# K's factors ahead of the first tables, gate and up weights in half-size transfers: a fused long convolution and quantized SwiGLU kernel on eight cores

## The chip, the cores and the metric

The kernel runs on all 8 cores of one Trainium2 chip, each with its own 16 of the 128 channels and its own copy of the program. The metric is device microseconds of the slowest core, as the median of several runs. The names of the engines are those of the profile: PE is TensorE's matmul side, PEld its weight loads, DVE is VectorE, ACT is ScalarE, POOL is GpSimd, SP is SyncE, which here only issues DMAs.

## What is computed

x has 32 batches, 128 channels and 2048 positions. Per channel a state-space layer gives a convolution kernel K of 2048 taps, and x is convolved with it; then each sequence of 2048 values goes through a quantized feed-forward block, and x is added:

```python
K = 2.0 * einsum('hn,hnl->hl', Ct, exp(dtA[:, :, None] * arange(L))).real    # 64 complex modes
y = irfft(rfft(x, 2L) * rfft(K, 2L))[..., :L] + x * D[:, None]               # causal convolution
y = y * (arange(L) < length)                                                 # a mask per batch
xb = y.astype(bfloat16)
qg, sg = dynamic_quant(xb, inv_gate);  qu, su = dynamic_quant(xb, inv_up)    # scale: row maximum / 127
inter = silu(qg @ w_gate.T * sg * s_wgate) * (qu @ w_up.T * su * s_wup)      # 2048 -> 1024
inter = clip(inter, -10, 10).astype(bfloat16)
qi, si = dynamic_quant(inter, inv_inter)
out = x + qi @ w_down.T * si * s_wdown                                       # 1024 -> 2048
```

## The kernel before

A core's 16 channels go in 4 groups of 4 (g or m from 0 to 3); with 32 batches that is 128 rows for the feed-forward block. The convolution is not done by FFT. The 2048 positions are cut into 16 blocks of 128. Within a super-block of 256 positions the first 256 taps of K act directly (`within`, L1568 and L1571, with `tab_t` or `d_last` as the table of taps). From one super-block to the next the 64 modes are carried as states: `states` (L1533) makes them with the table `tab_b`, `double` (L1545) carries them on, one call per step, and `from_states` (L1581) brings them back with the table `tab_c`. The operands are split into a high and a low f16 part: ACT makes the high part, DVE or POOL the low part.

The order of the work is written out by hand, one list of calls for each engine; semaphores tie them. What matters for the change:

**The head, 20 to 33 us.** DVE multiplies the powers of the modes into the table `d_of[0]` (`d_products`, L1129, and a sum, L1173), in two halves of two channels. ACT copies each half to f16 (`high_c_half`, L715), DVE makes its low part (`low_c`, L1135), and PE turns two channels into `tab_b` (`turn_b`, L1505, in `mm_ps`). DVE also makes K's factors `zt_f` (L1181 to L1183, "over_a"), PE multiplies them (L1745, 16 small f32 products, in `y_ps`), DVE adds D to the first tap (L1198, `k_fixed`), ACT and DVE split K in two (ACT L852, `k_hi`; DVE L1201, `k_lo`), SP writes it to DRAM (L459, `kpad`), and when that has landed (`k_out`) SP loads the shifted tables of taps (`load_t`, L414) and group 2 of x. On POOL's queue the rest of the weights waits for `k_out` as well. `keep_warm` (L1715) is products whose result nobody reads. `spread` on PE and ACT (L1726 or L1732, and ACT L800) brings the rows of scales to all partitions.

**The weights.** POOL issues all of them, since they are cast from f32 to bf16 on the way: gate (`wg`) in 4 transfers and up (`wu`) in 4, of four blocks of 128 rows each (`load_w`, L508), and down (`wd`) in 5 (`load_wd`, L512). Two transfers of gate start in the first 10 us, and the other six and all of up right after the wait for `k_out`; `wd` shares its room with early tables and is issued between 67 and 82 us. PE waits for `wg_in` and `wu_in` in front of every fourth block, and for all of `wd` at `down(0, 0)` (L1705).

**The middle, 80 to 120 us.** PE multiplies group 0 by the up weights in `up_both` (L1656: 16 blocks, two products each), with three calls of `double` for group 2 between its blocks. DVE's list there holds the low parts of group 2's states (`low_states`, L1141), the scaling and row maxima of group 1 (`scaled` L1263, `largest` L1270, `scale` L1276 and L1279), and the end of group 0's up path (`up` L1299, `inner` L1308 and L1312, `largest_inner` L1318). POOL rounds group 1's second operand (`rounded_up`, L649) when `scale(1, 1)` is done, and PE's `turn_q(1, 1)` (L1617) waits for it.

**The gate products of group 0** (`gate_up(0, 0)`, L1640) follow `states(1)`, then `turn_q(0, 0)`, which waits for ACT's rounding (`rounded_first`, L760).

Two lines of the code set what the rest of the weights waits for, on POOL:

```python
pool.wait_ge(k_out, 16)
load_w(0, 8)
```

## Time and profile before

| | |
|---|---|
| three runs, slowest core | 199.51, 200.43, 201.79 us; median 200.43 |
| the profiled execution | 200.29 us |
| its span on the slowest core (core 1) | 198.7 us |
| span of the eight cores | 195.2 to 198.7 us |
| PE busy on core 1 | 178.8 us (90%) |
| DVE, ACT, POOL busy | 140.2, 91.9, 83.0 us |
| DMA moved | 28.11 MB, 16 engines |

The span runs from the first to the last instruction of a core; the execution's own time is 1.59 us longer than the longest span. A row of a timeline gives start, busy time, engine, line, operation, output and inputs, shape and count; a bracket at its end is the idle time of the engine ahead of it and what ended that. A row can group several instructions in sequence, and the end of a matmul is modelled, so a row's busy time holds some 0.16 us beyond the last start. Lines are those of the kernel before. All rows are of core 1 where nothing else is said.

### The profile page before, as it was taken

What the parts mean: (1) busy time and instruction counts of PE and PEld (TensorE: products, weight loads), DVE (VectorE), ACT (ScalarE), POOL (GpSimd) and SP (SyncE); (2) the same over time, 40 slices, a digit from 0 to 9 for tenths busy, and PEclk for the clock granted to TensorE, in tenths of its full rate; (3) what the DMA queues carried; (4) which work ended last, traced back from release to release, by engine and by line L of the source; (5) the groups of instructions that cost most, each with busy time, mean ns of one, the idle gap of its engine ahead of it and who ended that gap; (6) DMA issues with size and microseconds to landing.
All of it is one profiled execution on the core that took longest, in us unless ns stands there. A gap on an engine that the chain in (4) does not pass through costs nothing.

```text
span 198.7 us, 3592 instructions; the slowest of 8 cores (195.2 to 198.7 us)
## 1 busy us (share of the span) xinstructions
PE 178.8 (90%) x1368; PEld 102.9 (52%) x1368; DVE 140.2 (71%) x295; ACT 91.9 (46%) x169; POOL 83.0 (42%) x105
## 2 busy tenths in 40 slices
PE   0999889968978999989879999999999999999990
PEld 0344176446654468935556674656744545544550
DVE  6999997986696333296993979786299946158552
ACT  2399965543766538224678445543502164320200
POOL 7639507102980791794059752100000170050871
PEclk9999999999996999999999999999999999999999
DMA  2999964999999999999999992113802574000244
GB/s 60 207 104 194 206 198 73 150 132 223 207 151 201 145 193 141 143 201 204 193 190 188 161 224 75 56 53 107 208 7 106 125 236 170 0 2 3 106 160 157
DMA packets 14695, 28.11 MB, mean 141 GB/s; under 512 B 1724, under 2 KB 4044, under 8 KB 14422
## 3 DMA queue, kind: packets, MB, share of 16 engines
q0 software_dynamic: 5328, 12.58, 41.4%
q1 hardware_dynamic: 9350, 15.29, 28.0%
q8 instruction: 11, 0.18, 0.4%
q14 instruction: 6, 0.05, 0.1%
HBM read 36.24 MB, written 4.22 MB: 204 GB/s over the span
## 4 chain that ended last, share of the span: by engine, by line
PE 62%; DVE 24%; issue 5%; ACT 5%; DMA 1%
PE mm_ps L1640 10%; PE y_ps L1640 7%; PE mm_ps L1705 6%; PE y_ps L1568 5%; DVE amax L1270 4%; PE y_ps L1581 4%; PE s_ps L1533 4%; PE y_ps L1705 3%; PE s_ps L1705 3%; DVE xs L1263 3%; PE s_ps L1640 3%; PE mm_ps L1505 3%; PE tp_ps L1617 3%; PE y_ps L1571 2%; PE s_ps L1545 2%
## 5 line engine op out<-in xcount | busy, mean ns | idle before, releaser
L649 POOL TENSOR_SCALAR xs<-xs,rs 128x2048 f32<-128x2048 f32 x4 | 7.9, 1970 | 47.8 <-DVE rs L1279 47.8
L1263 DVE TENSOR_TENSOR xs<-tp_ps,inv_gu 128x1024 f32<-128x1024 bf16 x16 | 18.7, 1217 | 12.2 <-PE tp_ps L1598 12.2
L1640 PE MATMUL y_ps<-wu,qT 128*128 128x512 bf16 x96 | 22.0, 379 | 0.0
L1640 PE MATMUL mm_ps<-wg,qT 128*128 128x512 bf16 x96 | 21.4, 379 | 0.0
L1270 DVE TENSOR_REDUCE amax<-xs 128x1 f32<-128x2048 f32 x8 | 18.2, 2277 | 0.0
L771 ACT ACTIVATE qT<-tp_ps 128x1024 bf16<-128x1024 int16 x14 | 13.8, 1020 | 6.7 <-PE tp_ps L1617 6.6
L644 POOL TENSOR_TENSOR q_gate<-q_gate,sw_u 128x512 f32<-128x512 f32 x8 | 10.0, 1276 | 15.1 <-ACT q_gate L778 15.1
L748 ACT ACTIVATE y<-y_ps 128x512 bf16<-128x512 f32 x16 | 9.4, 599 | 14.5 <-PE y_ps L1581 14.5
L1705 PE MATMUL mm_ps<-wd,tab_t 128*128 128x512 bf16 (+1 forms) x72 | 16.0, 367 | 0.0
L737 ACT ACTIVATE xst<-s_ps,sign 128x128 f16<-128x128 f32 x21 | 7.7, 365 | 15.6 <-PE s_ps L1545 13.0
L1640 PEld LDWEIGHTS mm_ps<-wg,qT 128*128 128x128 bf16 x96 | 9.3, 98 | 10.6
L1141 DVE SCALAR_TENSOR_TENSOR xst<-s_ps,sign,xst 128x128 f16<-128x128 f32 x21 | 7.2, 345 | 9.8 <-ACT xst L737 9.8
L1640 PEld LDWEIGHTS y_ps<-wu,qT 128*128 128x128 bf16 x96 | 9.0, 97 | 9.7
L1545 PEld LDWEIGHTS s_ps<-xst,lam 128*128 128x128 f16 x216 | 7.1, 96 | 10.5 <-issue 9.9
L754 ACT ACTIVATE xs<-xs,rs 128x2048 f32<-128x2048 f32 x3 | 6.0, 2004 | 12.8 <-DVE rs L1279 12.8
L1726 PE MATMUL tp_ps<-wd,pick 10*128 10x512 f32 x8 | 7.4, 1072 | 4.8 <-DMA wd<-s_down 4.8
L1545 PE MATMUL s_ps<-xst,lam 128*128 128x32 f16 x216 | 8.1, 176 | 3.6 <-DVE xst L1141 3.4
L1581 PE MATMUL y_ps<-xst,tab_c 128*128 128x224 f16 x72 | 8.6, 259 | 1.9 <-issue 1.9
L1705 PEld LDWEIGHTS mm_ps<-wd,tab_t 128*128 128x128 bf16 x72 | 6.8, 98 | 6.7 <-DMA wd<-w_down 0.3
L778 ACT ACTIVATE q_gate<-q_gate 128x512 f32<-128x512 f32 x8 | 5.0, 631 | 10.4 <-DVE q_gate L1287 10.3
L1640 PE MATMUL s_ps<-wg,qT 128*128 128x512 bf16 x32 | 9.2, 435 | 0.3 <-issue 0.3
L613 POOL TENSOR_TENSOR wd<-z_room 128x1024 f32<-128x1024 f32 x2 | 3.8, 1924 | 12.6 <-DVE wd L1155 12.6
(250 smaller groups left out, 402.2 us busy)
## 6 DMA issues: line engine op xcount, KB each, us to landing
wg<-w_gate POOLq DMA_DIRECT2D x4, 1024.0 KB, 19.5
wu<-w_up POOLq DMA_DIRECT2D x4, 1024.0 KB, 43.3
wd<-w_down POOLq DMA_DIRECT2D x3, 1024.0 KB, 25.8
inv_gu<-x_tok SPq DMA_DIRECT2D x2, 1024.0 KB, 9.8
x_stage<-x_conv SPq DMA_DIRECT2D x7, 256.0 KB, 10.8
out<-inv_gu SPq DMA_DIRECT2D x7, 256.0 KB, 2.4
qT<-x_conv SPq DMA_DIRECT2D x4, 256.0 KB, 9.4
tab_t<-kpad SPq DMA_DIRECT2D x2, 512.0 KB, 9.7
```

Source lines behind the costliest of these rows:

```text
L644: pool.tensor_tensor(out=gate, in0=gate, in1=sw_u[:, part], op=ALU.mult).then_inc(weighed, 1)
L649: pool.tensor_scalar(xs[:, 1, :], xs[:, 1, :], rs[:, 1:2], ROUND, ALU.mult, ALU.add).then_inc(t_ready[1], 1)
L748: act.activation(y[:, :, c, :], y_ps[:, c % 2, :].rearrange("p (i b) -> p i b", b=B), ACT.Copy, scale=1.0 / KSCALE).then_inc(y_ready, 1)
L771: act.activation(qT[:, n // 2, 8 * (n % 2):8 * (n % 2) + 8, :].rearrange("p k t -> p (k t)"), qT_ps[i][n].bitcast(I16), ACT.Copy).then_inc ...
L1263: last = dve.tensor_tensor(out=xs[:, g, part], in0=tp_ps[:, half, :], in1=inv_gu[:, g, part], op=ALU.mult)
L1270: dve.tensor_reduce(amax[:, g:g + 1], xs[:, g, :], axis=AX.X, op=ALU.max, apply_absolute_value=True).then_inc(amax_ready, 1)
L1533: last = pe.matmul(s_of[g][:, c, 0:SCOLS].rearrange("p (k b) -> p k b", b=B), tab_b[:, c, w, P * odd:P * odd + P], blocks(u_of[g][:, c, v, ...
L1545: last = pe.matmul(s_of[g][:, c, B * n + B:B * n + 2 * B], lam_of[g][:, w, c, :, :].rearrange("p f n -> p (f n)"), xst_of[g][:, v, c, B * ...
L1568: pe.matmul(y_ps[:, s, :], tab_t_g[:, c, 0:P, w], u[:, c, v, :], start=(w == 0 and v == 0), stop=False, skip_group_check=True)
L1581: last = pe.matmul(blocks(y_ps[:, s, :], 2 + odd, STATES), tab_c[:, c, w, P * odd:P * odd + P], xst[:, v, c, :].rearrange("p (k b) -> p k ...
L1640: last = pe.matmul(gu_ps[m][n], qT[:, g, k, :], w[:, k, 512 * half:512 * half + 512], start=(k == 0), stop=(k == NB - 1))
L1705: last = pe.matmul(dn_ps[m][n][:, 0:width], qiT_of[m % 2][:, k, :], wd[:, k, first:first + width], start=(k == 0), stop=(k == KIN - 1))
```

## The change

It has five parts.

1. On DVE, K's three factor instructions go ahead of all of `d_products`; the addition of D and the low part of K go between the two halves; `low_c` of the second half moves behind one `low_part`.
2. On ACT, `k_hi` moves ahead of the second `high_c_half`; one of the five `spread` copies stands ahead of `k_hi`, one between the two, and three behind the second `high_c_half`, ahead of `high_b(0, 0)`.
3. On PE, K's products go ahead of the first `turn_b` and of `keep_warm`, which has 2 products there in place of 4. Three products whose result nobody reads are added between `states(1)` and `turn_q(0, 0)`, behind a wait for all copies of `spread`.
4. Gate and up weights are loaded in 16 transfers of two blocks each; PE waits for 32 in place of 16.
5. In `up_both` the three calls of `double` stand behind blocks 4, 9 and 14 in place of 3, 7 and 11, and DVE's `up(0, 0)` and `up(0, 1)` move ahead by a step each.

```diff
             def load_w(g, k, count=4):
                 w, src, landed = ((wg, w_gate, wg_in), (wu, w_up, wu_in))[g]
-                pool.dma_start(w[:, k:k + count, :], src[k:k + count, :, :].rearrange("k p n -> p k n")
-                               ).then_inc(landed[k // 4], 16)
+                for at in range(k, k + count, 2):
+                    pool.dma_start(w[:, at:at + 2, :], src[at:at + 2, :, :].rearrange("k p n -> p k n")
+                                   ).then_inc(landed[k // 4], 16)
...
             high_c_half(0, 0, d0_ready, c0_hi)
-            spread(3)
-            high_c_half(0, 1, d0_ready, c0_hi)
-            spread(2)
-            high_b(0, 0)
+            spread(1)
             act.wait_ge(k_fixed, 1)
             act.activation(k_st[:, :, :, 0], k_ps[0:NC_F, :].rearrange("p (h c) -> p h c", c=NC_E),
                            ACT.Copy).then_inc(k_hi, 1)
+            spread(1)
+            high_c_half(0, 1, d0_ready, c0_hi)
+            spread(3)
+            high_b(0, 0)
             high_b(0, 1)
...
-            first, second = slice(0, CPG // 2), slice(CPG // 2, CPG)
-            for n, hs in enumerate((first, second)):
-                after(d_products(d_of[0][:, hs], d_part[0][:, hs], hs))
-                dve.tensor_tensor(out=d_of[0][:, hs], in0=d_of[0][:, hs], in1=d_part[0][:, hs],
-                                  op=ALU.add).then_inc(d0_ready[n], 1)
-            low_c((c0_hi, 1), 0, first, c0_lo)
-
...
             dve.tensor_tensor(out=zt_f, in0=zt_f, in1=f_t, op=ALU.add).then_inc(f_ready, 1)
-            low_c((c0_hi, 2), 0, second, c0_lo)
+            first, second = slice(0, CPG // 2), slice(CPG // 2, CPG)
+
+            def d0_sum(n, hs, products):
+                after(products)
+                dve.tensor_tensor(out=d_of[0][:, hs], in0=d_of[0][:, hs], in1=d_part[0][:, hs],
+                                  op=ALU.add).then_inc(d0_ready[n], 1)
+
+            d0_sum(0, first, d_products(d_of[0][:, first], d_part[0][:, first], first))
+            made = d_products(d_of[0][:, second], d_part[0][:, second], second)
+            dve.wait_ge(drow_scaled, 1)
+            dve.wait_ge(k_done, 1)
+            at_0 = k_ps[0:1, :].rearrange("p (h c) -> p h c", c=NC_E)[:, :, 0]
+            dve.tensor_tensor(out=at_0, in0=at_0, in1=drow, op=ALU.add).then_inc(k_fixed, 1)
+            low_c((c0_hi, 1), 0, first, c0_lo)
+            d0_sum(1, second, made)
+            dve.wait_ge(k_hi, 1)
+            dve.tensor_tensor(out=k_st[:, :, :, 1], in0=k_ps[0:NC_F, :].rearrange("p (h c) -> p h c", c=NC_E),
+                              in1=k_st[:, :, :, 0],
+                              op=ALU.subtract).then_inc(k_lo, 1)
...
             low_part(0, 0)
+            low_c((c0_hi, 2), 0, second, c0_lo)
             low_part(0, 1)
...
             low_states(2, 3)
+            up(0, 0)
             low_states(2, 4)
-            up(0, 0)
             up(0, 1)
+            low_states(2, 5)
             inner(0, 0)
-            low_states(2, 5)
             largest_inner(0, 0)
...
             spread(0, ROWS)
-            pe.wait_ge(u_hi, 1)
-            pe.wait_ge(id_ready, 1)
-            keep_warm(4)
-            turn_b(0, 0, 2)
             pe.wait_ge(f_ready, 1)
             pe.wait_ge(z_ready, 1)
...
             last.then_inc(k_done, 1)
+            pe.wait_ge(u_hi, 1)
+            pe.wait_ge(id_ready, 1)
+            keep_warm(2)
+            turn_b(0, 0, 2)
             turn_b(0, 2, 4)
...
             states(1)
+            pe.wait_ge(spread_out, SPREADS)
+            for _ in range(3):
+                pe.matmul(s_flat[:, 0:512], ident16[:, :], u0[:, 0, 0, :], start=True, stop=True, skip_group_check=True)
             turn_q(0, 0)
...
-            up_both(0, {3: (2, 1), 7: (2, 2), 11: (2, 3)})
+            up_both(0, {4: (2, 1), 9: (2, 2), 14: (2, 3)})
```

DVE at the head, before, from the products of the second half on (the first half's products and sum stand ahead of them): L1129 is `d_products`, L1173 the sum, L1135 `low_c`, L1181 to L1183 K's factors, L1190 `low_part`, L1198 the addition of D, L1149 `low_b`, L1201 the low part of K.

```order
L1129 TENSOR_TENSOR wd<-z_room 128x512 x2
L1173 TENSOR_TENSOR wd<-wd 128x512
L1135 TENSOR_TENSOR tab_c<-wd,tab_c 128x2x256
L1181 TENSOR_TENSOR xs<-z_room,xs 128x256
L1182 TENSOR_TENSOR xs<-z_room,xs 128x256
L1183 TENSOR_TENSOR xs<-xs 128x256
L1135 TENSOR_TENSOR tab_c<-wd,tab_c 128x2x256
L1190 TENSOR_TENSOR u<-x_stage,u 128x512 x2
L1198 TENSOR_TENSOR y_ps<-y_ps,xs 1x16
L1149 TENSOR_TENSOR tab_b<-mm_ps,tab_b 128x2x256
L1201 TENSOR_TENSOR q_gate<-y_ps,q_gate 16x256
```

The same place now, from the first of K's factors on (L1176 to L1178; L1131 is `d_products`, L1183 the sum, L1191 the addition of D, L1137 `low_c`, L1195 the low part of K, L1203 `low_part`).

```order
L1176 TENSOR_TENSOR xs<-z_room,xs 128x256
L1177 TENSOR_TENSOR xs<-z_room,xs 128x256
L1178 TENSOR_TENSOR xs<-xs 128x256
L1131 TENSOR_TENSOR wd<-z_room 128x512 x2
L1183 TENSOR_TENSOR wd<-wd 128x512
L1131 TENSOR_TENSOR wd<-z_room 128x512 x2
L1191 TENSOR_TENSOR y_ps<-y_ps,xs 1x16
L1137 TENSOR_TENSOR tab_c<-wd,tab_c 128x2x256
L1183 TENSOR_TENSOR wd<-wd 128x512
L1195 TENSOR_TENSOR q_gate<-y_ps,q_gate 16x256
L1203 TENSOR_TENSOR u<-x_stage,u 128x512
L1137 TENSOR_TENSOR tab_c<-wd,tab_c 128x2x256
```

Ahead of the first `low_c` stand now the three factors and the addition of D, and no longer the second half's sum; the low part of K stands ahead of both `low_part` and of the second `low_c`.

PE at the head, before, from the end of the first `spread` on: L1726 is `spread`, L1715 `keep_warm`, L1505 `turn_b`, L1745 K, L1533 `states`.

```order
L1726 MATMUL s_ps<-wd,pick 128x512 x2
L1715 MATMUL y_ps<-u,ident 128x512 x4
L1505 MATMUL mm_ps<-xst,tab_c 128x128 x12
L1745 MATMUL y_ps<-z_room,xs 16x16 x16
L1505 MATMUL mm_ps<-xst,tab_c 128x128 x12
L1715 MATMUL y_ps<-u,ident 128x512 x2
L1533 MATMUL s_ps<-u,tab_b 128x224 x24
```

And now (L1732 `spread`, L1747 K, L1721 `keep_warm`, L1511 `turn_b`, L1539 `states`):

```order
L1732 MATMUL s_ps<-wd,pick 128x512 x2
L1747 MATMUL y_ps<-z_room,xs 16x16 x16
L1721 MATMUL y_ps<-u,ident 128x512 x2
L1511 MATMUL mm_ps<-xst,tab_c 128x128 x24
L1721 MATMUL y_ps<-u,ident 128x512 x2
L1539 MATMUL s_ps<-u,tab_b 128x224 x24
```

K has left the place between the two halves of `turn_b` and follows the `spread` products directly.

DVE beside `up_both`, before, from the last `scaled` of group 1 on: L1263 is `scaled`, L1141 `low_states`, L1299 `up`, L1308 and L1312 `inner`, L1318 and L1322 `largest_inner`.

```order
L1263 TENSOR_TENSOR xs<-tp_ps,inv_gu 128x1024 x2
L1141 SCALAR_TENSOR_TENSOR xst<-s_ps,sign,xst 128x4x32 x2
L1299 SCALAR_TENSOR_TENSOR q_gate<-y_ps,sc,q_gate 128x512 x2
L1308 TENSOR_SCALAR q_gate<-q_gate 128x512
L1312 TENSOR_TENSOR q_gate<-q_gate,inv_i 128x512
L1141 SCALAR_TENSOR_TENSOR xst<-s_ps,sign,xst 128x4x32
L1318 TENSOR_REDUCE amax_i<-q_gate 128x1
```

And now (L1269 `scaled`, L1143 `low_states`, L1305 `up`, L1314 and L1318 `inner`, L1324 `largest_inner`):

```order
L1269 TENSOR_TENSOR xs<-tp_ps,inv_gu 128x1024 x2
L1143 SCALAR_TENSOR_TENSOR xst<-s_ps,sign,xst 128x4x32
L1305 SCALAR_TENSOR_TENSOR q_gate<-y_ps,sc,q_gate 128x512
L1143 SCALAR_TENSOR_TENSOR xst<-s_ps,sign,xst 128x4x32
L1305 SCALAR_TENSOR_TENSOR q_gate<-y_ps,sc,q_gate 128x512
L1143 SCALAR_TENSOR_TENSOR xst<-s_ps,sign,xst 128x4x32
L1314 TENSOR_SCALAR q_gate<-q_gate 128x512
L1318 TENSOR_TENSOR q_gate<-q_gate,inv_i 128x512
L1324 TENSOR_REDUCE amax_i<-q_gate 128x1
```

The two `up` stand one `low_states` earlier each, and the third `low_states` stands ahead of `inner`.

## Rows read from the trace of the kernel before

**Rows 1.** The cores: microseconds from first to last instruction, mean granted clock.

```profile
core 1: 198.7 us, clock 0.989
...
core 4: 198.4 us, clock 0.998
```

**Rows 2.** Timeline of PE on core 4, waits for weights.

```profile
89.77 1.90 PE L1656 MATMUL y_ps<-wu,qT 128*128 128x512 bf16 x8 [1.60 <-DMA wu<-w_up]
...
120.20 0.39 PE L1705 MATMUL mm_ps<-wd,tab_t 128*128 128x512 bf16 x1 [1.99 <-DMA wd<-w_down]
```

**Rows 3.** Timeline of PE on core 0, the same wait at `down(0, 0)`.

```profile
118.18 0.39 PE L1705 MATMUL mm_ps<-wd,tab_t 128*128 128x512 bf16 x1 [1.62 <-DMA wd<-w_down]
```

**Rows 4.** Timeline of PE on core 1, 43 to 61 us.

```profile
45.28 0.54 PE L1581 MATMUL y_ps<-xst,tab_c 128*128 128x224 f16 x4 [1.92 <-issue]
...
58.99 0.62 PE L1617 MATMUL y_ps<-ident,xs 128*128 128x128 bf16 x8 [1.07 <-ACT xs L760]
```

**Rows 5.** Busy time by stretch, cores 0 and 1; last columns PEclk, DMA share, GB/s.

```profile
61.00:64.50 3.50, 3.44 (x38) 1.90 (x38) 1.36 (x3) 1.71 (x5) 2.63 (x2) 1.00 1.07 188
...
61.00:64.50 3.50, 3.50 (x19) 1.46 (x20) 1.82 (x4) 2.00 (x3) 0.00 (x0) 0.53 1.09 199
```

**Rows 6.** Busy time by stretch, 28 to 31 us, of cores 0 and 4.

```profile
28.00:31.00 3.00, 3.00 (x25) 2.42 (x24) 2.93 (x7) 2.24 (x5) 0.00 (x0) 1.00 0.06 5
...
28.00:31.00 3.00, 3.00 (x20) 2.20 (x19) 2.93 (x7) 2.52 (x6) 0.00 (x0) 1.00 0.34 107
```

**Rows 7.** Timelines of SP and POOL on core 1, K's way out and the weights.

```profile
29.29 0.34 SPq L459 DMA_DIRECT2D kpad<-q_gate  x1
...
31.21 1.57 POOL L508 DMA_DIRECT2D wg<-w_gate  x2 [8.45 <-DMA kpad<-q_gate]
...
48.35 3.81 POOL L613 TENSOR_TENSOR wd<-z_room 128x1024 f32<-128x1024 f32 x2 [12.60 <-DVE wd L1155]
```

**Rows 8.** Timeline of SP on core 4, the same place.

```profile
28.60 0.34 SPq L459 DMA_DIRECT2D kpad<-q_gate  x1
30.83 0.38 SPq L414 DMA_DIRECT2D tab_t<-kpad  x1
```

**Rows 9.** Timeline of DVE on core 1, the head.

```profile
23.93 0.69 DVE L1173 TENSOR_TENSOR wd<-wd 128x512 f32<-128x512 f32 x1
24.54 0.69 DVE L1135 TENSOR_TENSOR tab_c<-wd,tab_c 128x512 f16<-128x512 f32 x1
25.14 0.42 DVE L1181 TENSOR_TENSOR xs<-z_room,xs 128x256 f32<-128x256 f32 x1
...
26.27 0.69 DVE L1135 TENSOR_TENSOR tab_c<-wd,tab_c 128x512 f16<-128x512 f32 x1
...
28.76 0.43 DVE L1201 TENSOR_TENSOR q_gate<-y_ps,q_gate 16x256 f16<-16x256 f32 x1
```

**Rows 10.** Timeline of PE on core 1, the head.

```profile
25.37 1.44 PE L1505 MATMUL mm_ps<-xst,tab_c 128*128 128x128 f16 x12 [1.37 <-DVE tab_c L1135]
...
28.96 1.06 PE L1715 MATMUL y_ps<-u,ident 128*128 128x512 f16 x2
...
32.44 0.81 PE L1715 MATMUL y_ps<-u,ident 128*128 128x512 f16 x3
```

**Rows 11.** Instructions of L512, POOL's issues of `wd`: nanoseconds min/median/max.

```profile
L512 POOL DMA_DIRECT2D wd<-w_down x5: 568/721/772, 70.8 to 82.3; - x5
```

**Rows 12.** Timelines of DVE, POOL and PE on core 1, 92 to 104 us.

```profile
92.55 0.35 DVE L1141 SCALAR_TENSOR_TENSOR xst<-s_ps,sign,xst 128x128 f16<-128x128 f32 x1 [1.04 <-ACT xst L737]
93.67 1.48 DVE L1299 SCALAR_TENSOR_TENSOR q_gate<-y_ps,sc,q_gate 128x512 bf16<-128x512 f32 x2 [0.77 <-PE y_ps L1656]
...
98.86 2.28 DVE L1270 TENSOR_REDUCE amax<-xs 128x1 f32<-128x2048 f32 x1
...
101.63 1.97 POOL L649 TENSOR_SCALAR xs<-xs,rs 128x2048 f32<-128x2048 f32 x1 [9.99 <-DVE rs L1279]
...
103.70 1.05 PE L1617 MATMUL tp_ps<-ident,xs 128*128 128x128 bf16 x16 [1.00 <-issue]
```

More of the change, by code:

```diff
@@ L1193, in _ @@
             low_part(0, 0)
+            low_c((c0_hi, 2), 0, second, c0_lo)
             low_part(0, 1)
-            dve.wait_ge(drow_scaled, 1)
-            dve.wait_ge(k_done, 1)
-            at_0 = k_ps[0:1, :].rearrange("p (h c) -> p h c", c=NC_E)[:, :, 0]
-            dve.tensor_tensor(out=at_0, in0=at_0, in1=drow, op=ALU.add).then_inc(k_fixed, 1)
             low_b(0, 0)
-            dve.wait_ge(k_hi, 1)
-            dve.tensor_tensor(out=k_st[:, :, :, 1], in0=k_ps[0:NC_F, :].rearrange("p (h c) -> p h c", c=NC_E),
-                              in1=k_st[:, :, :, 0],
-                              op=ALU.subtract).then_inc(k_lo, 1)
             low_part(0, 2)
@@ L1638, in gate_up @@
                     if m == 0 and n == 0 and k % 4 == 0:
-                        pe.wait_ge(wg_in[k // 4], 16)
+                        pe.wait_ge(wg_in[k // 4], 32)
                     last = pe.matmul(gu_ps[m][n], qT[:, g, k, :],
@@ L1651, in up_both @@
                     if k % 4 == 0:
-                        pe.wait_ge(wu_in[k // 4], 16)
+                        pe.wait_ge(wu_in[k // 4], 32)
                     if k % (NB // 2) == 0:
```

## The prediction

> **What bounds the kernel now.** I began with the spans of the cores, since the slowest one is the metric. Two cores stand out, core 1 with 198.7 us and core 4 with 198.4 [rows 1], and the timelines of PE on both say why, each in its own way.
>
> Core 4 waits for weights: 1.60 us for the last quarter of `wu` and 1.99 us for `wd`, until 120.20 [rows 2]. What comes behind that point takes 198.4 - 120.2 = 78.2 us. The reader is to see that DMA sets the end there: from `down(0, 0)` on PE has little idle time left, so a core's span is about 78.2 us plus the later of two times, PE's own arrival there and the landing of `wd`. Core 0 waits at the same place, 1.62 us until 118.18 [rows 3], so its PE arrived at 118.18 - 1.62 = 116.6. That is my number for a core that nothing disturbed.
>
> Core 1 is late by its own path. It arrives at 198.7 - 78.2 = 120.5, 3.9 later. 1.92 of that is one stall inside `from_states`, put down to "issue" [rows 4]. The other part is the clock: between 61 and 64.5 us core 1 was granted 0.53 and ran 19 products, where core 0 at 1.00 ran 38 [rows 5], so it lost 3.5 x 0.47 = 1.6 us at the lower level of 1.2 GHz. PE had sat idle for 1.07 us shortly before, waiting for ACT [rows 4].
>
> Then I looked at where DMA itself lies idle, since it is full elsewhere (share 1.07 and 1.09 [rows 5]). Between 28 and 31 us its share is 0.06 on core 0 and 0.34 on core 4 [rows 6]: POOL waits 8.45 us for K's way to DRAM before it issues the rest of the weights [rows 7]. This hole is what the change can fill.
>
> **K ahead.** Take DVE's order step by step [rows 9]. The three factors take 26.27 - 25.14 = 1.13 us, and now stand ahead of all products, which end at 23.93 + 1.13 = 25.06. The addition of D costs about 0.1 (one row of 16, an estimate), `low_c` 25.14 - 24.54 = 0.60, the second sum 24.54 - 23.93 = 0.61. So K's low part starts at 25.06 + 0.1 + 0.60 + 0.61 = 26.4 in place of 28.76, and ACT's high part has those 1.2 us beside it. SP issues K 2.4 us earlier, at 26.9 in place of 29.29. POOL went on 1.92 us after that [rows 7]. But K goes behind group 1's x on the same queue. Core 4 shows that: it issued K at 28.60, and the landing took 2.23 us [rows 8], while DMA was still at work there [rows 6]. So the gain for the weights is 2.4 us where the queue is empty (core 0) and can be nothing where it is not (core 4). For core 4 I take 0.5, nearer to its own row. Both ends stay in the range.
>
> **Halves.** Nothing in the trace shows a half transfer of gate. The nearest rows are POOL's issues of `wd`: the shortest of the five, at half the bytes, 0.57 us, the others up to 0.77 [rows 11], beside 1.57 / 2 = 0.79 for a whole one of gate [rows 7]. So 16 halves cost POOL 16 x 0.57 - 8 x 0.79 = 2.8 us more, of which the 12 behind K fall into 12.60 us in which it has nothing to do before 48.35 [rows 7]; if that cover were gone, the tables of group 2 would be late by it. The first bytes behind the wait can flow 0.79 - 0.57 = 0.2 us earlier. The bytes stay the same and DMA is full, so I take 0.2 us of gain; bounds 0 and 0.8 below, and above, a fixed cost for each transfer, under the rivals.
>
> The Trainium skill (DMA: Bandwidth & Descriptors, Rules for kernel authors) asks for at least 1 MiB in one DMA, and its section on the anatomy of a DMA gives a fixed part of about 2.0 us for each; 6 halves more of gate and up behind K than before would by that, one after the other, be an estimated 12 us.
>
> Core 4's `wd` so lands 0.7 earlier, at 119.5. Core 0's lands 2.6 earlier, at 115.6, which is before its PE comes.
>
> **The head of PE.** The first `low_c` moves by 1.13 + 0.1 - 0.61 = +0.6 us, and PE's first turn waited for it (1.37 us idle [rows 10]), so the turn starts at 26.0 in place of 25.37. On ACT three copies of `spread` now stand ahead of `high_b(0, 0)`; DVE's four low parts behind it end some 0.6 later as well. I carry +0.5 to `states(0)`: below, 0, if a larger part of it then runs at the higher clock; above, see the third rival.
>
> **The three added products** fall into the 1.07 us in which PE waits for ACT [rows 4]. They cost nothing there (3 x 0.27 = 0.8 [rows 10], an upper bound), and 0.8 at most where that wait is gone. If they keep core 1 from the lower level, it gains 1.6; below, 0.
>
> **The middle.** In `up_both` 2 products are left behind the last `double` in place of 8. Eight take 1.90 us [rows 2], without the modelled tail 1.74, so six take 1.3, and DVE's `up` can start at 92.4 in place of 93.67 [rows 12]. DVE sat idle for 1.04 + 0.77 = 1.81 us around it [rows 12]. Of this remain the time from 91.5 to 92.4 and about 0.3 at the next high part from ACT (an estimate): 0.6 us gained. The bounds are 0, if ACT is later, and 1.8. What follows hangs on it: DVE's row maximum at 98.86 releases POOL's rounding at 101.63, and PE waits for that (1.00 us, until 103.70 [rows 12]). So PE gets the 0.6 there. On core 4 block 12 of `wu` is wanted some 1.7 us earlier and the wait for it grows; as `wd` is later still, that is hidden.
>
> **The sum.** PE's arrival: 0.5 - 0.6 = -0.1. Core 0: 116.5 + 78.2 = 194.7. Core 1: 120.5 - 0.1 - 1.6 = 118.8, so 197.0, as nothing here touches its stall. Core 4: 119.5 + 78.2 = 197.7, now the slowest, 1.0 below 198.7. The profiled execution took 200.29, so it would take 199.3; it stood 0.14 below the median of the runs shown, so I forecast **199.4 us**, 0.5% less.
>
> **Rivals.**
> 1. The hole closes on every core, since the halves start early and x is out of the way sooner. For: on core 0 the queue is nearly empty [rows 6]. Against: core 4's 2.23 us [rows 8]. Then core 4's `wd` lands at 120.2 - 2.6 = 117.6 and ends at 195.8; core 1, with its stall, is the slowest with 197.0, or without it 195.1. With 1.7 for the execution and the median: 197.5 to 198.7, say 198.0.
> 2. Nothing arrives: another core has the stall and the low clock together, or the weights land as before: 200.2. For: both come from one core in eight.
> 3. Slower by the clock at the head. Products of 512 columns took 1.06 / 2 = 0.53 us at 28.96 and 0.81 / 3 = 0.27 at 32.44 [rows 10], although the clock's column reads 1.00 there [rows 6]: until about 30 us PE runs at the lower level and rises within `states(0)`, after the turns and `keep_warm` have kept it at work. Now the idle time ahead of the first turn is longer and `keep_warm` shorter. If the rise comes after `states(0)`, its 24 x 224 columns (10.5 x 512) cost up to 10.5 x 0.26 = 2.7 us more, with the 0.6 of the head 3.3. It decides once a core arrives after 119.5; with a stall like core 1's that is 116.6 + 3.3 + 1.9 = 121.8, so 200.0 and 201.7 for the execution. Against: the turns now stand back to back.
> 4. Each transfer costs a fixed time in series. Nearest row: K's 16 KB took 1.92 us from issue to release [rows 7]; 6 x 1.92 = 11.5 us later for `wd`, 211. Against: DMA's share is over 1.0 with whole transfers queued [rows 5], so such times lie beside other transfers' bytes. That is the Trainium skill's rule in this kernel; by that share the trace does not bear it out.
>
> **How the numbers follow.** Forecast 0.45 (198.6 to 200.4), rival 1 0.27, rival 2 0.12, rival 3 0.11, rival 4 0.05. A measurement of this kernel can tell about 1% from no change, that is below 198.4 or above 202.4. Faster: most of rival 1 and the low edge of the forecast, 0.32. Slower: rival 4 and the upper part of rival 3, 0.12. Within 1%: 0.56. The range for 8 in 10 reaches from 197.0 (rival 1 with a good middle) to 201.9 (rival 3).
>
> **What would show it.** K's issue by SP near 26.9 and POOL's next load 2.4 us earlier on cores like 0 but little on the late ones; PE's first turn near 26.0; no granted clock near 0.5 around 61 us on any core; DVE's `up` split around a `low_states`, and PE's wait at `turn_q(1, 1)` ending some 0.1 to 0.6 earlier; the wait at `down(0, 0)` gone on most cores. I am wrong if the slowest core no longer waits for `wd` and its time falls by over 2 us, if `states(0)` ends over 1 us later, or if whole stretches of DMA show a lower rate with halves.

## The result, and the profile after

The changed kernel took 198.24 us (median of four runs, 197.68 to 198.61); four runs of the kernel before beside it had a median of 201.11 us. The ratio is 0.9894, 95% interval 0.9844 to 0.9943. A second comparison, with six runs of the changed kernel (197.25 to 197.73), gave 0.9881, 0.9848 to 0.9914. The ratios compare the runs of the faster of two states alone, so they are not always the quotients of the medians. The changed kernel is faster by 1.1 to 1.2%, about twice the 0.5% that was forecast. The profiled execution took 198.20 us, 2.1 less than the one of before; 199.3 was forecast for it.

The cores of the changed kernel, to be read beside [rows 1]:

```profile
core 0: 194.1 us, clock 1.000
core 1: 196.5 us, clock 0.999
...
core 4: 196.4 us, clock 0.991
core 5: 196.6 us, clock 0.990
```

Core 4, which waited 1.60 and 1.99 us for weights before [rows 2], waits 0.40 for `wu` and 0.62 for `wd` now, and core 1 no longer has the low clock. Cores 0, 1 and 4 are the ones of the groups above; core 5 is the slowest now.

K's way out, timeline of SP, first core 0 and then core 1 (answers to [rows 7, 8]): the issue of K, and the issue of the first table, which waits for K's landing.

```profile
26.29 0.34 SPq L459 DMA_DIRECT2D kpad<-q_gate  x1
27.95 0.38 SPq L414 DMA_DIRECT2D tab_t<-kpad  x1
...
26.33 0.34 SPq L459 DMA_DIRECT2D kpad<-q_gate  x1
29.73 0.38 SPq L414 DMA_DIRECT2D tab_t<-kpad  x1
```

The issue is 3.0 us earlier on both. The landing took 1.66 us on core 0 and 3.40 on core 1; on cores 0, 2, 5 and 6 it was 1.7 to 2.3 us, on 1, 3, 4 and 7 3.4 to 4.6. It is one core of each neighbouring pair. So POOL went on between 28.07 and 31.20, where it had been 31.1 to 31.2 on all cores.

What holds K on the late cores is group 1's x, the load that SP issued last before it. SP's issues of it into `inv_gu` on core 1, and their time to landing:

```profile
L410 SPq DMA_DIRECT2D inv_gu<-x_conv x2: 479/618/758, 14.6 to 15.4; - x2
...
DMA to landing us min/median/max: 14.2/14.2/14.3
```

Here x was in at 15.4 + 14.3 = 29.7, and K at 29.73. On cores 2, 3, 4 and 7 x was in at 28.4, 30.8, 30.5 and 29.9, and K 0.1 to 0.2 us behind it. On cores 0, 5 and 6 x was in by 27.4, and K took the 1.65 us that it took on seven cores of the kernel before.

`wd` by its issue and landing, POOL of the changed kernel, core 0 and core 4. The last issue plus the longest time to landing tells when it was all there: 78.5 + 30.7 = 109.2 and 78.7 + 37.9 = 116.6.

```profile
L513 POOL DMA_DIRECT2D wd<-w_down x5: 566/721/772, 67.0 to 78.5; - x5
...
DMA to landing us min/median/max: 19.3/22.6/30.7
...
L513 POOL DMA_DIRECT2D wd<-w_down x5: 566/721/772, 67.2 to 78.7; - x5
...
DMA to landing us min/median/max: 27.5/31.3/37.9
```

In the kernel before, the same sum gives 116.9 to 120.2 on the eight cores. Timeline of PE at `down(0, 0)`, cores 0 and 3 (answers to [rows 2, 3]), and of PE's weight loads on core 4:

```profile
115.59 0.38 PE L1711 MATMUL mm_ps<-wd,tab_t 128*128 128x512 bf16 x1
...
116.80 0.39 PE L1711 MATMUL mm_ps<-wd,tab_t 128*128 128x512 bf16 x1 [0.57 <-DMA wd<-w_down]
...
116.60 0.10 PEld L1711 LDWEIGHTS mm_ps<-wd,tab_t 128*128 128x128 bf16 x1 [0.62 <-DMA wd<-w_down]
```

A wait for `wd` of over 0.2 us is left on cores 3 and 4. PE of core 0 comes at 115.59 where it came at 116.6.

What remains of the difference between cores lies ahead of that. On late cores a wait shows at the end of `spread`; timeline of ACT, then of PE, core 3:

```profile
50.49 0.63 ACT L710 ACTIVATE u<-x_stage 128x512 f16<-128x512 f32 x1 [2.22 <-DMA x_stage<-x_conv]
...
52.63 1.98 PE L1738 MATMUL s_ps<-xo,xs 128*128 128x512 f32 x4 [1.51 <-ACT inv_gu L801]
```

ACT waited 2.22 us for group 2's x, which SP issues behind K's landing, and the `spread` copies stand behind that on ACT. The head of PE on core 5, the slowest core (answers to [rows 10]):

```profile
25.39 1.44 PE L1511 MATMUL mm_ps<-xst,tab_c 128*128 128x128 f16 x12 [0.76 <-DVE tab_c L1137]
27.44 1.46 PE L1511 MATMUL mm_ps<-xst,tab_c 128*128 128x128 f16 x12 [0.61 <-DVE tab_c L1137]
28.69 1.06 PE L1721 MATMUL y_ps<-u,ident 128*128 128x512 f16 x2
29.54 3.75 PE L1539 MATMUL s_ps<-u,tab_b 128*128 128x224 f16 x24
33.13 0.81 PE L1721 MATMUL y_ps<-u,ident 128*128 128x512 f16 x3
```

`states(0)` took 33.13 - 29.54 = 3.59 us here and 2.30 to 3.56 on the others; in the kernel before 2.37 to 3.00. All at the higher level it takes 2.3.

### The profile page after: what moved, and what is told of

It is laid out like the page before. It is cut to its first block, busy times and chain, and to the rows that moved or that the text cites. A ratio compares the mean times of both kernels' runs of the same rounds, so it can differ in the third digit from the quotient of the medians.

```text
span 196.6 us, 3602 instructions; the slowest of 8 cores (194.1 to 196.6 us)
## 1 busy us (share of the span) xinstructions
PE 178.0 (91%) x1369; PEld 103.0 (52%) x1369; DVE 139.5 (71%) x295; ACT 92.1 (47%) x169; POOL 87.7 (45%) x113
## 4 chain that ended last, share of the span: by engine, by line
PE 62%; DVE 25%; ACT 6%; issue 4%; DMA 1%
PE mm_ps L1646 11%; PE y_ps L1646 7%; PE mm_ps L1711 6%; DVE amax L1276 4%; PE y_ps L1574 4%; PE y_ps L1587 4%; PE s_ps L1539 4%; PE y_ps L1711 4%; PE s_ps L1711 3%; PE tp_ps L1623 3%; PE s_ps L1646 2%; PE y_ps L1577 2%; PE mm_ps L1511 2%; PE s_ps L1551 2%; PE tp_ps L1738 2%
## 5 line engine op out<-in xcount | busy, mean ns | idle before, releaser
L1269 DVE TENSOR_TENSOR xs<-tp_ps,inv_gu 128x1024 f32<-128x1024 bf16 x16 | 18.7, 1217 | 10.1 <-PE tp_ps L1604 10.1
L1143 DVE SCALAR_TENSOR_TENSOR xst<-s_ps,sign,xst 128x128 f16<-128x128 f32 x21 | 7.2, 344 | 9.7 <-ACT xst L738 9.7
L1732 PE MATMUL tp_ps<-wd,pick 10*128 10x512 f32 x8 | 7.4, 1072 | 5.3 <-DMA wd<-s_down 5.3
L779 ACT ACTIVATE q_gate<-q_gate 128x512 f32<-128x512 f32 x8 | 5.1, 632 | 10.4 <-DVE q_gate L1293 10.3
L509 POOL DMA_DIRECT2D wg<-w_gate x8 | 6.1, 763 | 7.3 <-DMA kpad<-q_gate 6.7
```

The costliest lines, as they stand in the source:

```text
L1269: last = dve.tensor_tensor(out=xs[:, g, part], in0=tp_ps[:, half, :], in1=inv_gu[:, g, part], op=ALU.mult)
```

## The experiments

All kernels were compared with the kernel before on the same chip. "Release" is when POOL goes on behind K, "last wd" the sum above; both, and the start of `gate_up(0, 0)`, are the range over the eight cores.

| kernel | ratio, 95% interval | release | last wd | gate_up starts | states(0) lasts |
|---|---|---|---|---|---|
| before | 1 | 31.1 to 31.2 | 116.9 to 120.2 | 58.5 to 61.0 | 2.4 to 3.0 |
| e2_halves | 0.9926, 0.9896 to 0.9956 | 30.6 to 30.8 | 114.4 to 117.1 | 57.5 to 59.3 | 2.3 to 2.8 |
| e6_k_only | 0.9976, 0.9941 to 1.0011 | 28.7 to 30.6 | 110.0 to 118.5 | 58.7 to 61.4 | 2.3 to 3.3 |
| e1_whole | 0.9938, 0.9905 to 0.9972 | 28.7 to 31.4 | 109.3 to 117.6 | 58.6 to 59.8 | 2.3 to 3.2 |
| e11_early_halves | 0.9890, 0.9836 to 0.9944 | 28.2 to 30.1 | 109.7 to 116.6 | 58.2 to 60.1 | 2.3 to 3.1 |
| again | 0.9881, 0.9848 to 0.9914 | 28.3 to 30.7 | 109.1 to 115.7 | 58.9 to 60.3 | 2.3 to 3.5 |
| e3_late_k | 0.9854, 0.9809 to 0.9899 | 30.7 to 30.8 | 115.2 to 117.8 | 57.7 to 60.8 | 2.3 to 3.1 |
| e10_warm | 0.9823, 0.9782 to 0.9864 | 28.5 to 29.7 | 110.9 to 115.9 | 58.2 to 59.4 | 2.4 |
| e13_late_k_warm | 0.9932, 0.9888 to 0.9976 | 30.8 to 31.9 | 113.3 to 118.5 | 57.7 to 60.7 | 2.6 to 2.8 |

**The changed kernel again** (`again`), no edit.

> The changed kernel as it is, once more, as the measure for the runs beside it on the same chip. Theory 1 (K's early issue on the cores whose queue is empty fills the hole in DMA, and these cores' early end leaves the others more bandwidth): 198.2 us, with four cores on which K lands within 2 us of its issue and wd at 107 to 111 us, four on which it lands after 3 to 5 us and wd at 115 to 117. Theory 2 (halves raise the rate of the transfers): the same time, with wd early on no fixed number of cores.

197.51 us. Four cores had their last `wd` at 109.1 to 109.9, four at 114.6 to 115.7. In the first profile the early ones were cores 0, 2, 5 and 6, here 1, 2, 5 and 6: which core of a pair is early changes, that it is one of each does not.

**Whole transfers** (`e1_whole`).

```diff
-                for at in range(k, k + count, 2):
-                    pool.dma_start(w[:, at:at + 2, :], src[at:at + 2, :, :].rearrange("k p n -> p k n")
-                                   ).then_inc(landed[k // 4], 16)
+                pool.dma_start(w[:, k:k + count, :], src[k:k + count, :, :].rearrange("k p n -> p k n")
+                               ).then_inc(landed[k // 4], 16)
...
-                        pe.wait_ge(wg_in[k // 4], 32)
+                        pe.wait_ge(wg_in[k // 4], 16)
```

> The changed kernel with gate and up weights in 8 whole transfers. Theory 1: the halves do nothing, 198.2 us plus or minus 0.5, wd lands as in the changed kernel (about 108 to 117 us). Theory 2: the early landings come from the halves, so wd lands at 115 to 120 us again, PE waits at down(0, 0) on several cores, and the time is 199.5 to 200.5 us.

198.97 us, ratio 0.9938, with the changed kernel at 0.9881 beside it. Theory 1 said that the halves do nothing, and that fell: the four late cores had their last `wd` at 116.8 to 117.6, 2 us later, three of them waited 0.5 to 1.2 us for `wu`, and the head was late as well: K was issued at 26.7 to 26.95. DVE and POOL of core 6 say why, first this kernel:

```profile
3.95 0.64 DVE L978 TENSOR_SCALAR xs<-xs 128x32 f32<-128x32 f32 x1
...
3.64 0.97 POOL L508 DMA_DIRECT2D wg<-w_gate  x1 [0.29 <-issue]
```

and the changed kernel on the same chip:

```profile
3.96 0.18 DVE L979 TENSOR_SCALAR xs<-xs 128x32 f32<-128x32 f32 x1
...
3.65 1.65 POOL L509 DMA_DIRECT2D wg<-w_gate  x2 [0.29 <-issue]
```

Beside the issue of a whole transfer of gate this small instruction took 0.64 us and ended as the issue ended (4.59 and 4.61); beside a half it took 0.18. So it was on seven of eight cores of the kernel before and on all eight of e1 and e6. DVE is the chain of the head, so the 0.46 us arrive in full at K's issue. Halves do not take the hold away, the instruction slips past it: on core 3 of `again`, whose DVE was 1.1 us late, another one of the kind that began 0.1 us later took 0.70 us beside a half.

```profile
4.06 0.70 DVE L1000 TENSOR_SCALAR xs<-xs 128x32 f32<-128x32 f32 x1
```

The Trainium skill (SBUF — State Buffer, SBUF: two separate sides) has VectorE, for some of its instructions, and GpSimd share one pair of ports, which one of them holds for a whole instruction while the other stands. The 0.64 us, which end with POOL's issue, agree with that. The 0.70 us end at 4.76, 0.2 behind the first half's issue (0.92 us from 3.64), so what ended them is open.

**Halves alone** (`e2_halves`), on the kernel before; PE's waits for 32 in place of 16 go with it.

```diff
-                pool.dma_start(w[:, k:k + count, :], src[k:k + count, :, :].rearrange("k p n -> p k n")
-                               ).then_inc(landed[k // 4], 16)
+                for at in range(k, k + count, 2):
+                    pool.dma_start(w[:, at:at + 2, :], src[at:at + 2, :, :].rearrange("k p n -> p k n")
+                                   ).then_inc(landed[k // 4], 16)
```

> The kernel before with the halves alone. Theory 1: no change, 200.4 to 201.1 us, K issued at 29.3 and wd landing at 117 to 120 us on all cores. Theory 2: wd lands 3 us earlier on most cores, its wait is gone, 199 us. A fixed price for each transfer would show as wd up to 11 us later (rival 4 of the prediction).

198.6 us, ratio 0.9926: some 60% of the whole gain, without K's new order. The last `wd` came 2.7 us earlier in the mean of the cores (115.9 for 118.6) though K was issued only 0.45 earlier. The rate of DMA between 50 and 80 us, in the mean of the eight cores, was 177 GB/s for 171 (with whole transfers and K's order alone 175, in e1 176.5); core 0, kernel before:

```profile
50.00:80.00 30.00, 27.73 (x280) 19.13 (x281) 15.73 (x25) 18.24 (x32) 21.13 (x19) 1.00 1.07 170
```

and with halves:

```profile
50.00:80.00 30.00, 28.06 (x280) 19.07 (x278) 15.73 (x25) 18.63 (x32) 20.05 (x18) 1.00 1.08 178
```

The share of the engines is as full as before, and more bytes flow. Why is open, and e1 shows that a part of the rise comes without halves. The Trainium skill (DMA: Bandwidth & Descriptors, Rules for kernel authors) asks for 1 MiB or more in one DMA. A half is 512 KB as it is written and 1 MiB as it is read in f32, so by one count it is below that; it was better by 0.7% here, with DVE's 0.45 us at the head in that.

PE gained too. Its head on core 5 of e2:

```profile
24.77 1.44 PE L1506 MATMUL mm_ps<-xst,tab_c 128*128 128x128 f16 x12 [1.31 <-DVE tab_c L1136]
...
28.22 0.59 PE L1716 MATMUL y_ps<-u,ident 128*128 128x512 f16 x2
28.65 2.59 PE L1534 MATMUL s_ps<-u,tab_b 128*128 128x224 f16 x24
31.08 0.81 PE L1716 MATMUL y_ps<-u,ident 128*128 128x512 f16 x3
```

The first turn is 0.6 us earlier and its wait shorter, and the two products of `keep_warm` took 0.59 us together in place of 1.06: the clock had risen ahead of `states(0)`, which starts at 28.65 in place of 29.82.

**K's order alone** (`e6_k_only`), on the kernel before: the change's edits of DVE, ACT and PE at the head, here PE's.

```diff
-            pe.wait_ge(u_hi, 1)
-            pe.wait_ge(id_ready, 1)
-            keep_warm(4)
-            turn_b(0, 0, 2)
             pe.wait_ge(f_ready, 1)
             pe.wait_ge(z_ready, 1)
...
             last.then_inc(k_done, 1)
+            pe.wait_ge(u_hi, 1)
+            pe.wait_ge(id_ready, 1)
+            keep_warm(2)
+            turn_b(0, 0, 2)
```

> The kernel before with the new order of the head alone (K's factors first on DVE, K ahead on PE and ACT): whole transfers, the middle as before, no added products. Theory 1: wd lands at 108 to 117 us, no wait at down(0, 0) of over 0.6 us; PE arrives there at about 116.5, so 198.5 to 199.5 us. Theory 2: weights gain at most 0.2 us on the slow cores, 200 us.

199.94 us, ratio 0.9976, no difference that the measurement can tell. The weights did come earlier, on the latest core by 1.7 us, 118.5 for 120.2. PE did not: `gate_up` started at 59.8 in the mean for 59.4. Theory 1 had the weights nearly right (118.5 on core 2, where it allowed 117) and forgot the price at the head.

**K's order undone** (`e3_late_k`): the same edit backwards on the changed kernel, on all three engines; halves, middle and the three products stay.

```diff
-            keep_warm(2)
-            turn_b(0, 0, 2)
             turn_b(0, 2, 4)
```

> The changed kernel with the head as before (K behind the first turn, its low part late on DVE); halves, middle and the three products stay. Theory 1 (as the two runs of the halves alone and of K alone suggest: the halves carry most of the gain, and the old head lets PE reach the higher clock sooner): K issued at 28.8, wd lands at 114.5 to 117, states(0) takes about 2.5 us, PE arrives at down(0, 0) at 115 or waits up to 2 us there for wd; 197.3 to 198.0 us, as the changed kernel. Theory 2 (K's early issue is the main part): wd at 117 to 120 us, 199.0 to 199.8 us.

197.79 us, ratio 0.9854, not slower than the changed kernel. PE waited 0.4 to 1.4 us for `wd` on six cores, but `gate_up` had started at 58.7 in the mean for 59.3. So as the change stands, K's early issue is worth nothing that can be measured.

**The middle undone** (`e4_old_middle`).

```diff
-            up(0, 0)
             low_states(2, 4)
+            up(0, 0)
             up(0, 1)
-            low_states(2, 5)
             inner(0, 0)
+            low_states(2, 5)
...
-            up_both(0, {4: (2, 1), 9: (2, 2), 14: (2, 3)})
+            up_both(0, {3: (2, 1), 7: (2, 2), 11: (2, 3)})
```

> The changed kernel with the middle as before: the three calls of double behind blocks 3, 7 and 11, up one low_states later. Theory 1: from the first block of up_both to turn_q(1, 1) it is 19.4 us again in place of 18.6 to 18.8, PE arrives at down(0, 0) 0.8 to 1.0 us later, at 116.5 to 118, and the time is 0.8 us longer than that of the changed kernel on this chip (about 198.3). Theory 2: the middle's gain is lost again behind turn_q(1, 1), no change, 197.5.

198.5 us, ratio 0.9895 (0.9849 to 0.9941). The time cannot tell 0.8 us from nothing, the trace can. From the first block of `up_both` to `turn_q(1, 1)`, PE of core 0, this kernel (81.20 to 100.81, 19.6 us):

```profile
81.20 1.89 PE L1662 MATMUL y_ps<-wu,qT 128*128 128x512 bf16 x8
...
100.81 1.05 PE L1623 MATMUL tp_ps<-ident,xs 128*128 128x128 bf16 x16 [1.00 <-issue]
```

and the changed kernel (80.48 to 99.06, 18.6 us):

```profile
80.48 2.10 PE L1662 MATMUL y_ps<-wu,qT 128*128 128x512 bf16 x9
...
99.06 1.05 PE L1623 MATMUL tp_ps<-ident,xs 128*128 128x128 bf16 x16 [1.00 <-issue]
```

The middle is worth 0.8 to 1.0 us to PE. The wait at its end is as long as in [rows 12], and only ends earlier; a new one of 0.74 us, for the last `low_states`, stands ahead of it at 93.28 and is hidden by it.

**K issued by POOL** (`e8_k_by_pool`).

```diff
-            sp.wait_ge(k_hi, 1)
-            sp.wait_ge(k_lo, 1)
-            sp.dma_start(kp[:, PAD:KROW, :].rearrange("h (a c) v -> a h (c v)", c=NC_E),
...
+            pool.wait_ge(k_hi, 1)
+            pool.wait_ge(k_lo, 1)
+            pool.dma_start(kp[:, PAD:KROW, :].rearrange("h (a c) v -> a h (c v)", c=NC_E),
...
             pool.wait_ge(k_out, 16)
```

> The changed kernel with K's write issued by POOL, on its own queue, in place of SP's. Theory 1 (K waits behind group 1's x because both are on SP's queue): K has landed within 2.2 us of its issue on all eight cores, POOL goes on at 28.0 to 28.6 on all, and the four late cores' wd comes 2 us earlier than 114.6 to 115.7; PE sets the end, so the time is 197.5, unchanged. Theory 2 (the DMA engines themselves are busy with x): four cores still get K 3 to 4 us after its issue.

198.03 us, ratio 0.9868 (0.9822 to 0.9913). Theory 1 fell. POOL of core 0, then of core 1:

```profile
27.03 0.65 POOL L650 DMA_DIRECT2D kpad<-q_gate  x1 [5.70 <-DVE q_gate L1195]
29.33 2.85 POOL L505 DMA_DIRECT2D wg<-w_gate  x4 [1.66 <-DMA kpad<-q_gate]
...
26.69 0.65 POOL L650 DMA_DIRECT2D kpad<-q_gate  x1 [5.33 <-DVE q_gate L1195]
30.88 2.85 POOL L505 DMA_DIRECT2D wg<-w_gate  x4 [3.54 <-DMA kpad<-q_gate]
```

On POOL's queue K still takes 2.3 us on the even cores and 3.0 to 4.2 on the odd ones. It is group 1's x again, issued by SP: on cores 1, 3 and 7 that was in at 30.5, 30.1 and 29.4 us, and K 0.1 behind it (on core 5 0.6). So theory 1 had the load right and the reason wrong: K waits for x on either queue, and what holds it is shared by the queues. In the nine profiles in which SP issues K early, K took 1.7 us or landed at most 0.3 us behind this x on 71 of 72 cores. The Trainium skill (DMA: Bandwidth & Descriptors, Issuing engines are not separate DMA queues) says that DMAs of all issuing engines run on the same 16 engines and interleave; the 4.2 us of core 1 agree.

**The head of PE filled** (`e10_warm`).

```diff
-            keep_warm(2)
+            keep_warm(5)
             turn_b(0, 0, 2)
+            keep_warm(1)
             turn_b(0, 2, 4)
```

> The changed kernel with 5 in place of 2 products of keep_warm ahead of the first turn and 1 between its two halves, so that PE has work in the 1.5 and 0.6 us in which it waited for low_c. Theory 1 (the longer idle time of PE at the head, and the shorter keep_warm, put off the rise of the clock into states(0)): states(0) takes 2.3 to 2.6 us on all cores in place of 2.7 to 3.5, gate starts 0.5 to 1 us earlier, the time falls by about 0.6 us, to 196.9 where the changed kernel has 197.5. Theory 2 (the rise comes when it comes): states(0) still 2.7 to 3.5 us, 197.5; where the products end behind the wait, up to 0.4 us more.

197.09 us (196.76 to 197.38), ratio 0.9823, the fastest kernel of the study. `states(0)` took 2.41 or 2.42 us on every core; core 0:

```profile
25.38 1.44 PE L1511 MATMUL mm_ps<-xst,tab_c 128*128 128x128 f16 x12 [0.70 <-DVE tab_c L1137]
26.61 0.63 PE L1721 MATMUL y_ps<-u,ident 128*128 128x512 f16 x1
27.43 1.46 PE L1511 MATMUL mm_ps<-xst,tab_c 128*128 128x128 f16 x12 [0.18 <-DVE tab_c L1137]
28.68 0.76 PE L1721 MATMUL y_ps<-u,ident 128*128 128x512 f16 x2
29.28 2.58 PE L1539 MATMUL s_ps<-u,tab_b 128*128 128x224 f16 x24
31.69 0.81 PE L1721 MATMUL y_ps<-u,ident 128*128 128x512 f16 x3
```

The two products ahead of `states(0)` took 0.76 us here and 0.59 on the other seven cores, for 1.06 at the lower level, so the rise now lies ahead of `states(0)`, and not within it.

**The late K with a filled head** (`e13_late_k_warm`), on e3.

```diff
-            keep_warm(4)
+            keep_warm(7)
             turn_b(0, 0, 2)
```

> The kernel with the head as before, halves, the new middle and the three products, and 7 in place of 4 products of keep_warm ahead of the first turn, so that PE has no idle time there. Beside the fastest kernel so far (the changed one with the filled head, ratio 0.982) it tells what K's early issue is worth when the clock has risen in both. Theory 1: states(0) takes 2.3 to 2.5 us from 28.6 to 29.0 on all cores, gate starts at 57.6 to 58.3, but wd lands at 115 to 118 and PE waits for it up to 2 us: ratio 0.984 to 0.988, so K's early issue is worth 0.3 to 0.5%. Theory 2 (K's early issue gives nothing at all): 0.982.

200.0 us (198.19 to 202.97 in twelve runs), ratio 0.9932: slower than both theories said. `gate_up` started at 57.7 on the three cores that nothing held. On the other five ACT waited 1.7 to 3.6 us for group 2's x; core 6:

```profile
48.87 0.63 ACT L710 ACTIVATE u<-x_stage 128x512 f16<-128x512 f32 x1 [1.72 <-DMA x_stage<-x_conv]
51.37 0.63 ACT L710 ACTIVATE u<-x_stage 128x512 f16<-128x512 f32 x1 [1.88 <-DMA x_stage<-x_conv]
```

On three of the five K itself took 2.5 to 2.8 us to land, though group 1's x was in ahead of its issue; why is open. `states(0)` took 2.6 to 2.8 us though the clock had risen ahead of it; on core 0 PE waited inside it for `low_b`. Beside this kernel K's early issue is worth 0.9932 - 0.9823 = 1.1%, and a part of it is x, not weights. Beside e3, the better kernel with a late K, which ran on the same chip as e10, it is 0.3% (197.09 for 197.79 us), and the intervals overlap. The profiled execution took 198.44 us; what made others 201 us and more is open, so the 1.1% is an upper end.

**Without the three products** (`e5_no_three`).

```diff
-            pe.wait_ge(spread_out, SPREADS)
-            for _ in range(3):
-                pe.matmul(s_flat[:, 0:512], ident16[:, :], u0[:, 0, 0, :], start=True, stop=True, skip_group_check=True)
             turn_q(0, 0)
```

> The changed kernel without the three added products between states(1) and turn_q(0, 0). Theory 1 (they lie in PE's wait for ACT and cost nothing; they can at most keep a core from the low clock behind it, which one core of eight showed in the kernel before): PE waits about 1.07 us at turn_q(0, 0) in place of 0.42, gate starts 5.5 us after states(1) as with them, the ratio to the kernel before stays at 0.988 plus or minus 0.003, and the granted clock falls between 61 and 65 us on no core or on one. Theory 2 (they are what keeps the clock up): several cores show a granted clock of 0.5 to 0.6 there and the time is 0.8% longer.

197.73 us, ratio 0.9860 (0.9813 to 0.9908). `gate_up` follows `states(1)` after 5.5 us with and without them. Core 1 had the low clock:

```profile
61.00:64.50 3.50, 3.50 (x24) 1.47 (x22) 0.78 (x4) 1.49 (x3) 0.12 (x1) 0.73 1.04 191
```

In the profiles without these products it fell there on 2 of 32 cores, in those with them on none of 80. That fits a guard of the clock, but 2 of 32 are too few to show one: 23 of the 32 had a wait of 1.07 us ahead of it, and 21 of these kept their clock.

**Halves only ahead of K** (`e11_early_halves`): gate's first eight blocks in halves, all behind K in whole transfers; PE's waits go with them.

```diff
-                for at in range(k, k + count, 2):
+                step = 2 if g == 0 and k < 8 else 4
+                for at in range(k, k + count, step):
```

> The changed kernel with halves only for the two transfers of gate ahead of K; the six behind K whole. Theory 1 (the halves do two things: DVE's instruction beside the first issue takes 0.18 in place of 0.64 us, which moves the whole head 0.45 us, and the transfers behind K land sooner on the cores that get K late): K issued at 26.3 as with all halves, but the last wd at 117 to 117.6 us as with whole transfers, waits for wu of about 1 us and for wd of 0.3 to 0.5 us on the late cores, and a ratio to the kernel before between 0.988 (all halves) and 0.994 (whole), about 0.991. Theory 2 (only the head matters): last wd at 115 to 116, ratio 0.988.

198.43 us, ratio 0.9890. K was issued at 26.3 as with all halves, and the late cores' last `wd` came at 116.2 to 116.6, 1 us later than with them and 1 us earlier than with none; the waits for `wd` were 0.2 and 0.6 us, for `wu` there were none. The interval reaches over both theories' times, and the trace stands between them: theory 1 said 117 to 117.6 and waits for `wu`, theory 2 115 to 116. So what the halves behind K are worth in time is not shown.

**Single blocks behind K** (`e12_single_blocks`): 24 transfers of 256 KB for 12 of 512; PE's waits go with them.

```diff
-                for at in range(k, k + count, 2):
+                step = 2 if g == 0 and k < 8 else 1
+                for at in range(k, k + count, step):
```

> The changed kernel with single blocks (256 KB) behind K: 24 transfers in place of 12; the four halves ahead of K stay. Theory 1 (smaller transfers let the streams share the engines more finely, and POOL pays 0.76 us for each issue whatever its size): POOL needs 24 x 0.76 = 18.2 us behind K, until 46.5 to 49.5, which is hidden up to 48.35; so wd lands within 1 us of the halves' 109 to 116, and the time is within 0.5 us of the changed kernel, ratio 0.986 to 0.991. Theory 2 (the price is POOL's issue): POOL's products of group 2's tables start 1 to 2 us late on the late cores and PE waits for them, ratio 0.992 to 0.996.

200.13 us (198.58 upward), ratio 0.9978 (0.9940 to 1.0016): the gain is gone, and by neither theory. POOL of core 3:

```profile
28.23 4.34 POOL L510 DMA_DIRECT2D wg<-w_gate  x8 [6.72 <-DMA kpad<-q_gate]
32.49 8.53 POOL L510 DMA_DIRECT2D wu<-w_up  x16
47.60 3.82 POOL L615 TENSOR_TENSOR wd<-z_room 128x1024 f32<-128x1024 f32 x2 [6.58 <-DVE wd L1158]
```

24 issues took 12.9 us, 0.54 each, and POOL still had 6.58 us to spare; the weights landed as with halves. What is late is group 2's x: ACT of core 5 waited for it,

```profile
52.13 0.63 ACT L711 ACTIVATE u<-x_stage 128x512 f16<-128x512 f32 x1 [2.41 <-DMA x_stage<-x_conv]
```

and three of the four late cores had such waits of 1.8 to 2.7 us. That accounts for a part: the profiled execution took 198.84, the median is 1.3 more.

## Why the prediction was right or wrong

**What bounds the kernel** was right: the later of the weights and PE's own way at `down(0, 0)`, and some 78 us behind it (78.5 on core 0 now). Both came down, so the end did. One thing was missed: core 1 was taken as late by its own path alone, but its `wd` landed at 120.2 too, and PE's weight load waited for it:

```profile
120.22 0.10 PEld L1705 LDWEIGHTS mm_ps<-wd,tab_t 128*128 128x128 bf16 x1 [0.32 <-DMA wd<-w_down]
```

So both limits stood together there. Core 1 came out at 196.5 for 197.0 forecast, in part by luck: it kept its clock, but its stall inside `from_states`, which nothing in the change touches, was 0.99 for 1.92 us. Such stalls of 0.6 to 1.9 us, put down to "issue", stand on one to three cores in nine of the fourteen profiles, and no run shows what makes them.

**K ahead** was right in size on its own: issued at 26.7 to 26.95 with whole transfers (e1, e6), 26.9 forecast, and 0.45 more with halves. That the gain would depend on the core was right: 0 to 3.1 us. So was the load that K waits for, group 1's x. That the queue makes it wait was wrong: on POOL's it waited for the same x (e8). Which core is late is not fixed, as the forecast had it for core 4: in the changed kernel's first profile SP issued the last of this x at 13.5 to 14.2 us on the early cores and at 14.8 to 17.1 on the late ones. Missed altogether: SP issues group 2's x behind K's landing, and ACT, then PE, wait for that on late cores. The prediction counted the weights alone.

**Halves** are the term that was mis-sized: 0.2 us was taken, with 0 and 0.8 as bounds. Alone they brought the last `wd` of the latest core from 120.2 to 117.1 and PE's `gate_up` from 59.4 to 58.2 in the mean, worth 0.7%. Two things were missed: that DVE was held for 0.46 us beside POOL's first issue, which stood in the trace of before, and that the weights flow faster as halves, which did not. The cost to POOL was mis-sized the other way: a half of up takes 0.77 us in the median, as long as a whole one (0.78), not 0.57. The row taken for it has the same bytes but 128 long rows in place of 256 short ones; single blocks, with 128 rows, took 0.66. It was hidden, as said: 10.4 to 11.2 us of idle time are left on cores 1 and 0.

**The sum failed at the step that set its number, "Core 4's `wd` so lands 0.7 earlier, at 119.5".** It landed at 116.6. K had little part in that: POOL went on only 0.2 us earlier on this core (30.93 for 31.10), and with halves alone its `wd` was there at 116.7 (e2). So the term that failed is that of the halves. In the second comparison the latest core had it at 115.7. With it the forecast's slowest core fell away, and nearly rival 1's outcome came, which put the time at 198.0: PE's weight loads waited for `wd` only on cores 3 and 4, by 1.06 and 0.62 us. Its mechanism came only by half, since K still lands late on four cores. The prediction had named one sign of being wrong that did come: the slowest core, now core 5, does not wait for `wd`, and the profiled execution is 2.1 us shorter.

**The head of PE.** The first turn was forecast at 26.0; with K's order alone it was at 25.84, with halves at 25.39. `states(0)` was to start 0.5 later and started 0.27 earlier. But it took up to 3.59 us for 3.00 at most before, and 2.87 and 3.06 in the mean of the two profiles for 2.68: rival 3's clock, at 0.2 to 0.6 us of the 2.7 that it named. K's order earns nothing with it (e6, e3); in e10, where the rise lies ahead of `states(0)`, `gate_up` starts at 58.4 in the mean for 59.3 (`again`).

**The three products** cost nothing, as said. **The middle** was forecast at 0.6 us and measured 0.8 on core 0, with the same 1.00 us of wait at its end. PE's arrival at `down(0, 0)` on core 0 moved 1.0 in place of 0.1: `gate_up` started at 58.87 as before, so the head cost nothing there in place of 0.5, the middle gave 0.8, and 0.2 came behind it.

**Rival 4**, a fixed price for each transfer in series, is excluded: six more transfers behind K made `wd` earlier.

**The tail** was taken as the same on all cores and is not quite. DVE's last instruction in the changed kernel, core 0 and core 5:

```profile
190.17 0.42 DVE L1361 TENSOR_TENSOR inv_gu<-mm_ps,inv_gu 128x256 f32<-128x256 f32 x1
...
191.13 0.42 DVE L1361 TENSOR_TENSOR inv_gu<-mm_ps,inv_gu 128x256 f32<-128x256 f32 x1
```

From there to the end of the span it is 3.5 us on core 0 and 5.0 on core 5 (and on core 4, its neighbour): the last write out was slower. That, and not PE, makes core 5 the slowest, by 0.1 us ahead of core 1, whose PE came at 117.97 and whose tail is as long as core 0's.

## What to carry to other kernels

Ask of a step that releases others who all of them are: K's landing held the weights, but group 2's x as well, and each bound the end in another variant. A move that leaves PE idle where its clock has still to rise can eat its own gain: here K's order was worth nothing that could be measured until four more products without a reader filled the gap, and then 0.3% beside the better kernel with a late K (e3) and 1.1% beside the other (e13). The size of a queued transfer is worth a trial in both directions: 512 KB beat 1 MB by 0.7%, a part of which is DVE's hold at the head, and with 256 KB behind K the gain was gone.
